# Graph network kernel: attribute splits stored once and read three times, and ScalarE's waits for row copies moved

**Profiler page.** The page is one execution under the profiler, slowest core; times in us unless marked ns, Lnnn a source line. Parts: engine busy times, 40 slices in busy tenths (PEclk is TensorE's granted clock), DMA queues, the critical chain, the costliest instruction groups (busy, mean ns, idle before and its releaser), DMA issues. The chain is left out here.

```text
span 2799.7 us, 50246 instructions
## 1 busy us (share of the span) xinstructions
PE 1853.1 (66%) x14611; PEld 1446.8 (52%) x14611; DVE 1564.5 (56%) x4031; ACT 861.7 (31%) x1484; POOL 936.1 (33%) x1182
## 2 busy tenths in 40 slices
PE   1777777779999999778525544544555555555488
PEld 0333444459999999745413433333444344333477
DVE  7856866665444444465434555555555555555753
ACT  1687566641111111121212222222222222222420
POOL 3311211131000000000166666666666666666100
PEclk9988988879999999889755555555555555555699
DMA  4211111110000000800132222222222222222200
GB/s 138 93 49 41 42 70 56 70 63 2 2 2 2 2 2 2 311 1 3 37 44 49 49 49 48 47 49 48 50 50 49 49 50 49 49 48 48 69 1 18
DMA packets 86652, 133.19 MB, mean 48 GB/s; under 512 B 48616, under 2 KB 55656, under 8 KB 86462
## 3 DMA queue, kind: packets, MB, share of 16 engines
q1 hardware_dynamic: 40398, 83.53, 8.8%
q0 software_dynamic: 25344, 38.98, 6.9%
q10 hardware_dynamic: 20720, 8.06, 1.3%
HBM read 95.89 MB, written 34.58 MB: 47 GB/s over the span
## 5 line engine op out<-in xcount | busy, mean ns | idle before, releaser
L1430 POOL DMA_INDIRECT counts<-p_rows,rows x784 | 745.6, 951 | 498.4 <-issue 224.0
L931 PE MATMUL ps_hop<-y,counts 128*128 128x192 f16 x6250 | 525.0, 247 | 21.6 <-DVEq L818 12.3
L1659 PE MATMUL ps_e_z<-e_w_q,counts 128*128 128x96 f32 x1568 | 364.1, 427 | 259.8 <-ACT counts L1595 219.9
L931 PEld LDWEIGHTS ps_hop<-y,counts 128*128 128x128 f16 x6250 | 520.0, 98 | 26.5 <-DVEq L818 12.4
L1659 PEld LDWEIGHTS ps_e_z<-e_w_q,counts 128*128 128x128 f32 x1568 | 341.8, 330 | 295.8 <-ACT counts L1595 249.9
L560 DVE TENSOR_TENSOR hot_w<-iota_w,places_now 128x1600 f16<-128x1600 f16 x300 | 297.0, 990 | 156.0 <-PE ps_counts L586 137.1
L586 PE MATMUL ps_counts<-hot_w,hot_p 128*128 x1196 | 287.6, 372 | 117.5 <-DVE hot_p L560 77.4
L1670 PE MATMUL ps_e_seg<-counts 128*128 128x192 f16 x784 | 140.7, 359 | 301.9 <-DVE counts L1470 151.1
L1670 PEld LDWEIGHTS ps_e_seg<-counts 128*128 128x128 f16 x784 | 100.4, 138 | 385.3 <-issue 198.2
L1595 ACT ACTIVATE counts<-ps_e_u 96x1024 f32<-96x1024 f32 x98 | 99.9, 1019 | 642.0 <-remote 591.1
L527 POOL TENSOR_TENSOR places_now<-places,origins (+1 forms) x302 | 115.4, 383 | 428.0 <-DVE hot_p L560 278.3
(11 more groups left out here) (401 smaller groups left out, 2483.4 us busy)
## 6 DMA issues: line engine op xcount, KB each, us to landing
counts<-count_rows SPq DMA_DIRECT2D x30, 800.0 KB, 6.6
count_rows<-attr_split SPq DMA_DIRECT2D x25, 800.0 KB, 3.8
counts<-p_rows,rows POOLq DMA_INDIRECT x784
e_attr<-attr_parts SPq DMA_DIRECT2D x99, 72.0 KB
attr_parts<-attr_split SPq DMA_DIRECT2D x9, 784.0 KB, 15.9
attr<-attr_parts SPq DMA_DIRECT2D x50, 140.6 KB
e_dst_rows<-dst_row SPq DMA_DIRECT2D x99, 64.0 KB
e_w_q<-q_rows ACTq DMA_DIRECT2D x392, 12.0 KB
```

Of the source, the lines that this page charges most:

```text
L931: mm = pe.matmul(ps[:, r, 0:2 * D], k.counts[:, m, b, :], y[:, odd, b, :], start=b == 0, stop=b == NB - 1)
L1430: nc.gpsimd.indirect_dma_start(z[:, slot, j, :], None, k.p_rows, bass.IndirectOffsetOnAxis(rows, 0)) \
L1659: mm = pe.matmul(ps_z[:, two, j // (STEP_TILES // 2), at:at + D], u_hot[:, two, j * P:(j + 1) * P], w_q[:, fed, j // Q_TILES, :], start=Tr ...
```

**Timings so far.**

- median of 3 runs: 2815.41 us (2802.81 to 2816.22)
- the profiled execution: 2801.42 us, span 2799.7 us
- TensorE busy: 1853.1 us (66%)
- VectorE busy: 1564.5 us (56%)
- ScalarE busy: 861.7 us (31%)
- GpSimd busy: 936.1 us (33%)
- mean granted TensorE clock: 0.735 of full speed
- `attr_parts<-attr_split` stores: 9 of 784.0 KB, median 15.9 us from issue to landing
- `attr<-attr_parts` loads: 50 of 140.6 KB
- `e_attr<-attr_parts` loads: 99 of 72.0 KB

**Reference program.**

```python
# a layer takes edge_index = stack([src, dst]); every layer is x = x + layer(relu(layernorm(x)))
# layer 2
edge_feat = batchnorm(relu(edge_attr @ W_edge + b_edge))        # over all 100000 edges
message = concat([x[row], x[col], edge_feat], axis=1)
message = batchnorm(relu(message @ W_msg + b_msg))
agg = segment_sum(message, col)
```

**Change tried.** The tensor `attr_parts` in DRAM shrinks from 36 rows to 12 and is written by three stores. Every load of it names the 12 rows three times by an access pattern with a step of zero, and still fills 36 partitions. ScalarE waits for three stores ahead of its first window, and for the row copies only ahead of its first write to `counts`, which comes in the second block.

```diff
-        k.attr_parts = nc.dram_tensor("attr_parts", (PRODUCTS, TILES * P), BF16, kind="Internal").ap()
+        k.attr_parts = nc.dram_tensor("attr_parts", (3 * DE, TILES * P), BF16, kind="Internal").ap()
...
                 sp.dma_start(attr[0:PRODUCTS, :],
-                             k.attr_parts[:, bass.ds(n * (U_PARTS * U_EDGES), U_PARTS * U_EDGES)]).then_inc(attr_in, 16)
+                             k.attr_parts[:, bass.ds(n * (U_PARTS * U_EDGES), U_PARTS * U_EDGES)].unsqueeze(0)
+                             .broadcast_to([3, 3 * DE, U_PARTS * U_EDGES])).then_inc(attr_in, 16)
...
-            for j in range(3):
-                for i in range(3):
-                    sp.dma_start(k.attr_parts[(3 * j + i) * DE:(3 * j + i + 1) * DE, :]
-                                 .rearrange("r (p e) -> p r e", p=P), k.attr_split[:, i, :, :]).then_inc(k.parts_stored, 16)
+            for i in range(3):
+                sp.dma_start(k.attr_parts[i * DE:(i + 1) * DE, :].rearrange("r (p e) -> p r e", p=P),
+                             k.attr_split[:, i, :, :]).then_inc(k.parts_stored, 16)
...
-            sp.wait_ge(k.parts_stored, 16 * 9)
+            sp.wait_ge(k.parts_stored, 16 * 3)
...
-            act.wait_ge(k.parts_stored, 16 * 9)
-            act.wait_ge(k.lows_stored, 16)
-            act.wait_ge(k.row_stored, 16 * COPIES)
+            act.wait_ge(k.parts_stored, 16 * 3)
...
             def turn(d, n):
                 lo, hi = PARTS[n]
+                if isinstance(d, int) and d == 0 and n == 0:
+                    act.wait_ge(k.lows_stored, 16)
+                    act.wait_ge(k.row_stored, 16 * COPIES)
...
-                sp.dma_start(attr[0:PRODUCTS, fed, :], k.attr_parts[:, bass.ds(s * STEP, STEP)]).then_inc(landed, 16)
+                sp.dma_start(attr[0:PRODUCTS, fed, :], k.attr_parts[:, bass.ds(s * STEP, STEP)].unsqueeze(0)
+                             .broadcast_to([3, 3 * DE, STEP])).then_inc(landed, 16)
```

**Estimate beforehand.** It took TensorE's second window, fed by VectorE batch by batch until 88.45 us, to bound the edge stage's start. The first load's earlier issue with VectorE's knock-on summed to about 2 us off 2815: 2813 us, range 2802 to 2822.

**Outcome.** Run time went up by 1.2%.

The changed kernel takes 2845.70 us (median of 4 runs, 2836.31 to 2848.55), the kernel before 2813.13 us beside it: a ratio of 1.0116, with a 95% interval of 1.0098 to 1.0134. It is slower by about 33 us, above the range that was given. The profiled execution has a span of 2846.8 us. It is the longest of the four, and the profiled execution of the kernel before, with 2799.7 us, was shorter than each of the four that were timed. So the two traces differ by 47.1 us and not by 33.

What follows compares the result with a forecast made beforehand.

Steps and rivals of the forecast that it cites:

- ScalarE's 34.7 us wait for the row copies: Start of the edge stage: the wait goes, first bank could be emptied at 78.72 us instead of 85.82, hardly any on path.
- The first attribute load: Start of the edge stage: issued some 14 us earlier, ending 0.88 us of TensorE idle; with VectorE's knock-on 1 to 2 us.
- Fewer stores: Edge stage's start: shorter DMA load may start the first loop sooner, at most by the few microseconds before its first batch.
- Later loads: Count loop: loads still follow the matmuls freeing their buffer, so TensorE's other waits, 7.9 us less 0.88, stay.
- In the message stage: Message-stage loads: same bytes moved and hardly waited for; nearly all TensorE and ScalarE idle time there has other causes.
- The strongest way to the other side: Threefold read on fewer DMA engines lands about 2 us later; some 20 early loads exposed, up to 35 us; 8% for slower.
- the longer issue costs the time: Rival for the rows-outside run: repeated read or longer issue costs, 2835 to 2850 us, issue near 720 ns; no chance given.
- the form costs whether hidden or not: Rival for the two-buffer run: count-stage load form costs by issue or other traffic, 2835 us or more; no chance given.

**Why the prediction was wrong.**

The main cause of the loss is the form of the attribute loads in the count stage. The new pattern names 12 rows three times with the 3 outside, and three DMA engines then carry the load: the DMA share during one load was 0.19 of 16 engines, against 0.56 before, and 3 small packets end a load, against 12. In the trace of the changed kernel TensorE waits 42.7 us for these loads instead of 13.8, and its mean clock in the stage falls from 0.89 to 0.82. With this form in the count stage's loads alone, and nine stores and all old waits in place, the kernel took 2857.69 us against 2813.73 (a ratio of 1.0150). With the full change but the 12 rows outside and the 3 repeats inside, it took 2818.55 us (1.0007). What failed in the prediction is the step that took all loads after the first to be waited for as before.

Point by point:

- ScalarE's 34.7 us wait for the row copies was said to be off the path. That was right. In the changed kernel ScalarE takes its first window at 79.87 us instead of 85.82, and TensorE closes its second at 88.73 against 88.45. With the full change and the 12 rows outside ScalarE is as early, and the time is that of the kernel before. With these waits alone moved, the kernel took 2811.85 us (0.9995), but ScalarE then waited 34.8 us for the nine stores instead, so that run shows little.
- The first attribute load was said to come some 14 us earlier and to save TensorE 0.88 us. The saving was right, and the load came 19.6 us earlier, at 67.20 us instead of 86.80. But this is 1 us.
- Fewer stores were said perhaps to start the first loop sooner. They did not. TensorE's first counting matmul came 9.4 us after the stage's start before (59.16 us) and 9.3 us after it with the change (59.91 us), though the DMA share from 50 to 78 us fell from 0.99 to 0.63.
- Later loads were said still to follow the matmuls that free their buffer, so that the other waits stay. This is the step that failed. The point of issue stayed, but the landing did not, and the sum had put its change at nothing. One load was issued at 113.71 us and TensorE, idle for 1.70 us, started on it at 118.70, 5.0 us later; the load at the same place before, issued at 114.34 us, was in use at 117.64, 3.3 us later, without a wait. With one buffer each load lies between two units. From 78 to 200 us the waits rose from 7.9 us to 19.3, and over the whole count stage from 13.8 to 42.7. With the same slow loads issued a unit ahead into a second buffer the waits were 10.3 us and the time 2813.47 us.
- The clock was not in the sum at all. After a gap of 1.70 us it fell to half, and four matmuls took 1.90 us instead of 1.02. Over the count stage the same 2847 matmuls were busy 33.0 us longer, beside 28.9 us of added waits. The stage grew by 49.0 us, so some of this took the place of other idle time.
- In the message stage, which later goes through the edges in steps, nothing was said to change. At most there is a small gain. With that stage's loads alone in the new form the kernel took 2811.91 us against 2822.99 (0.9966), on one chip. The stage itself lasts 1217.3 us in the trace of the kernel before, and 1211.3 and 1222.3 us in two traces of the changed kernel. Whether this stage gains, and by what, is open.
- The strongest way to the other side named the right mechanism: a threefold read on fewer DMA engines, landing some 2 us later (by the two loads above at least 1.7 us, since the one before had landed when TensorE came to it), and about 2840 us. It was given a chance of 8%, and the size of the pattern's outer dimension was not counted. That its 2840 us come near the 2845.70 measured is in part luck: some 20 exposed loads of 2 us each are 40 us and not 35, 35 us on top of 2813 would be 2848, the added waits were 28.9 us, and the lower clock, which it left out, came on top of them. The Trainium skill, page "DMA: Bandwidth & Descriptors", section "Why a DMA increments its semaphore by 16 and not by 1", says that the number of DMA engines is the largest one up to 16 that divides the slowest dimension of both patterns. By that rule 36 rows give 12 engines, three times 12 rows give 3, and 12 rows three times give 12. The traces agree: 12, 3 and 12 small packets end a load, and the share of 0.19 of 16 engines agrees with 3. The times follow the same order, with 2813, 2846 and 2819 us.

A rival was that the longer issue costs the time, since it rose from 317 to 722 ns a load. With the rows outside it was 784 ns and the loss was gone, though a cost of up to some 7 us stays within that run's interval. Another was that the form costs whether hidden or not. With the same slow loads going to two buffers, one unit ahead, the kernel took 2813.47 us (0.9999). Two buffers with the old loads were not run beside it.

**What to carry to other kernels.**

When a load is rewritten as a broadcast read, look at the outermost count of its access pattern before its bytes: three copies outside put this load on three DMA engines, and the same read with the 12 rows outside took the time back. Ask next whether the load is exposed, which a single buffer between two matmuls makes it; a load that is issued a unit ahead can be slow at no cost that showed here. Where TensorE waits in short gaps, count the lower clock after a gap beside the gap itself: here TensorE was busy 33.0 us longer beside 28.9 us of added waits.

**What was not expected of the hardware.**

- A threefold read is longer to issue, whichever dimension is outside: a median of 722 ns with the 3 outside and 784 ns with the 12 rows outside, against 317 ns for 36 plain rows.
- With the message stage's loads alone on fewer DMA engines the kernel measured a ratio of 0.9966 (0.9952 to 0.9980), a small gain where these loads ran ahead. It was seen on one chip, and no trace shows where it comes from.
- One load of 36 packets of 4000 bytes is ended by 12 small packets with 36 rows outside or 12 rows outside, and by 3 with the 3 outside, so the packet count of a short stretch seems to tell on how many DMA engines a load runs.
- Taking six of nine stores out of a stretch in which the DMA engines were 99% busy gained nothing that shows: the full change with the loads' rows outside is at 1.0007 (0.9991 to 1.0024). The longer issue of its loads may hide a gain of a few microseconds.
